# One of two channels of a long convolution done by three sums on pairs of chunks

### Which function is being tuned?

```python
# x: (128, 64, 1024); K: one filter of 1024 taps per channel, from 64 complex modes
dtA = (-exp(log_A_real) + 1j * A_imag) * dt[:, None]
K = 2.0 * einsum('hn,hnl->hl', Ct, exp(dtA[:, :, None] * arange(1024))).real
y = causal_convolution(x, K) + x * D[:, None]        # by FFT in the reference
u = y * (arange(1024) < length[:, None])[:, None, :]
scores = softmax(u @ router_weight.T + router_bias)  # 64 experts
topk_w, topk_idx = top_k(scores, 8)
out = x + u * topk_w.sum(-1) + w_dense @ expert_bias # w_dense: the 8 weights, else 0
```

### Which lines change?

The second channel of groups 1 to 30 is convolved on pairs of chunks. The even filter tiles (F) act on the sum of each pair of input chunks (`middle`); its negative is copied to the place of the even output chunks; differences of filter tiles then act on the even input chunks, added to the odd outputs (`odds`), and on the odd input chunks, added to the even outputs (`evens`), which the mask negates. Each of the three sums has 12 matmuls, where the two halves before had 12 and 24. The filter matmul gives 34 rows of 64 taps (the differences too) instead of 16. The input pairs are added on GpSimd, and their parts split on ScalarE and VectorE; the shared sum is copied by ScalarE. Another 512 KB of filter tiles is loaded per group. Group 0 and group 31 stay as they were.

```diff
+NK = 2 * NA + 2
+ROW = P + NK * NI
+STEPS = 11
...
         toeplitz = bass.AP(filters.tensor, filters.offset + 1, [[2 * ROW, H], [1, P], [ROW, 2], [1, L]])
+        difference = bass.AP(filters.tensor, filters.offset + 1 + P + L, [[2 * ROW, H], [1, P], [ROW, 2], [1, L]])
+        even_tiles = bass.AP(filters.tensor, filters.offset + 1,
+                             [[2 * ROW, H], [ROW, 2], [1, P], [2 * P, HALF], [1, P]])
...
-        toe = [sb(f"toe{i}", [P, 2, L], F32R) for i in range(4)]
+        toe = [sb(f"toe{i}", [P, 2, L], F32R) for i in range(2)]
+        toe_f = [sb(f"toe_f{i}", [P, 2, HALF, P], F32R) for i in range(2)]
+        toe_g = [sb(f"toe_g{i}", [P, 2, L], F32R) for i in range(2)]
+        pairs = sb("pairs", [P, HALF, B])
+        s_hi = sb("s_hi", [P, HALF, B], F32R)
+        s_lo = sb("s_lo", [P, HALF, B], F32R)
...
-            def load_toeplitz(g, k):
-                for j in range(2):
-                    slot = (2 * k + j) % 4
-                    if not (isinstance(g, int) and g < 2):
-                        sp.wait_ge(conv_half, 4 * g - 6 + 2 * j)
-                    if j == 0:
-                        sp.wait_ge(filter_written, 16 * g + 16)
-                    sp.dma_start(toe[slot][:, :, :].bitcast(F32), toeplitz[2 * g + j]).then_inc(toe_loaded[slot], 16)
+            def load_tiles(g, k):
+                if not (isinstance(g, int) and g < 2):
+                    sp.wait_ge(conv_half, 4 * g - 6)
+                sp.wait_ge(filter_written, 16 * g + 16)
+                sp.dma_start(toe[k % 2][:, :, :].bitcast(F32), toeplitz[2 * g]).then_inc(toe_loaded[k % 2], 16)
+                if paired(g):
+                    if not (isinstance(g, int) and g < 3):
+                        sp.wait_ge(middle_done, g - 2)
+                    for part in range(2):
+                        sp.dma_start(toe_f[k % 2][:, part, :, :].bitcast(F32), even_tiles[2 * g + 1][part])\
+                          .then_inc(f_loaded[k % 2], 16)
+                if not (isinstance(g, int) and g < 2):
+                    sp.wait_ge(conv_half, 4 * g - 4)
+                sp.dma_start(toe_g[k % 2][:, :, :].bitcast(F32), (difference if paired(g) else toeplitz)[2 * g + 1])\
+                  .then_inc(g_loaded[k % 2], 16)
...
             def group(g, it, k):
                 if there(g + 2):
                     sp.wait_ge(u_lo_ready, g + 1)
+                    if paired(g):
+                        sp.wait_ge(s_ready, g)
...
+            def add_pairs(g, it, k):
+                pool.wait_ge(u_loaded[k % 2], 32 * it + 16 * (k // 2) + 16)
+                if not (isinstance(g, int) and g < 2):
+                    pool.wait_ge(s_lo_ready, g - 1)
+                nc.gpsimd.tensor_tensor(pairs[:, :, :], us[k % 2][:, 0::2, 1, :], us[k % 2][:, 1::2, 1, :],
+                                        ALU.add).then_inc(s_ready, 1)
...
                     phases(it + 1)
                 if there(g - 2):
                     residual(g - 2, it, k - 2, 0)
+                if paired(g + 1):
+                    add_pairs(g + 1, it + (k + 1) // UNROLL, (k + 1) % UNROLL)
+                if there(g - 2):
                     residual(g - 2, it, k - 2, 1)
...
+            def split_pairs(g):
+                act.wait_ge(s_ready, g)
+                if not (isinstance(g, int) and g == 1):
+                    act.wait_ge(middle_done, g - 1)
+                nc.scalar.activation(s_hi[:, :, :], pairs[:, :, :], ACT.Copy).then_inc(s_hi_ready, 1)
+            def copy_middle(g):
+                act.wait_ge(middle_done, g)
+                act.wait_ge(z_half, 4 * g)
+                nc.scalar.activation(y[1][:, 0:HALF, :], y[1][:, HALF:NC, :], ACT.Copy, scale=-1.0)\
+                  .then_inc(copied, 1)
...
+                if paired(g):
+                    copy_middle(g)
                 if k == 2 and there(g + UNROLL - k):
                     tables(it + 1)
                 if there(g - 1):
...
                         ins = nc.scalar.activation(escore[:, j, :], token[:, j, :], ACT.Exp,
                                                    bias=neg_max[:, j:j + 1], accum_out=esum[:, j:j + 1])
                     ins.then_inc(exp_done, 1)
+                if paired(g + 1):
+                    split_pairs(g + 1)
                 if there(g + 2):
                     round_filter(g + 2)
...
+                if differences:
+                    dve.wait_ge(done, STEPS * nb + 10)
+                    nc.vector.tensor_tensor(tab_w[:, c0:c1, NA + 4:NK + 2], tab_w[:, c0:c1, 2:2 + NA],
+                                            tab_w[:, c0:c1, 0:NA], ALU.subtract).then_inc(done, 1)
...
+            def split_pairs(g):
+                dve.wait_ge(s_hi_ready, g)
+                nc.vector.tensor_tensor(s_lo[:, :, :], pairs[:, :, :], s_hi[:, :, :].bitcast(F32), ALU.subtract)\
+                  .then_inc(s_lo_ready, 1)
+            def masked_odds(g, k):
+                dve.wait_ge(conv_half, 4 * g + 3)
+                nc.vector.tensor_tensor(zs[k][:, 1::2, 1, :], y[1][:, HALF:NC, :], mask[:, 1::2, :], ALU.mult)\
+                  .then_inc(z_half, 1)
+            def masked_evens(g, k):
+                dve.wait_ge(conv_half, 4 * g + 4)
+                nc.vector.scalar_tensor_tensor(zs[k][:, 0::2, 1, :], y[1][:, 0:HALF, :], -1.0, mask[:, 0::2, :],
+                                               ALU.mult, ALU.mult).then_inc(z_half, 1)
...
                     low_weights(g - 2)
+                if paired(g):
+                    split_pairs(g)
                 masked(g, it, k, 0, 0)
...
-                masked(g, it, k, 1, 0)
+                if paired(g):
+                    masked_odds(g, k)
+                else:
+                    masked(g, it, k, 1, 0)
                 if there(g + 2):
                     add_skip(g + 2)
                 if tables_next and k == 0:
                     reduce_phases(it + 1, 0, HB, *steady, steps=(0, 1))
                 if tables_next and k == 1:
                     reduce_phases(it + 1, 0, HB, *steady, steps=(2, 3, 4))
-                masked(g, it, k, 1, 1)
+                if paired(g):
+                    masked_evens(g, k)
+                else:
+                    masked(g, it, k, 1, 1)
...
+            def terms(first, into, tile, hi, lo):
+                work = [(d, p) for d in range(HALF) for p in range(3)]
+                for n, (d, p) in enumerate(work):
+                    part, moving = ((0, hi), (0, lo), (1, hi))[p]
+                    ins = nc.tensor.matmul(into[:, d:HALF, :], tile(part, d), moving[:, 0:HALF - d, :],
+                                           start=first and n == 0, stop=n == len(work) - 1,
+                                           skip_group_check=not first)
+                return ins
+            def middle(g, it, k):
+                pe.wait_ge(f_loaded[k % 2], 64 * it + 32 * ((k + 1) // 2))
+                pe.wait_ge(s_lo_ready, g)
+                pe.wait_ge(z_half, 4 * g)
+                terms(True, y[1][:, HALF:NC, :], lambda part, d: toe_f[k % 2][:, part, d, :], s_hi, s_lo)\
+                  .then_inc(middle_done, 1)
+            def odds(g, it, k):
+                pe.wait_ge(g_loaded[k % 2], 32 * it + 16 * (k // 2) + 16)
+                pe.wait_ge(copied, g)
+                terms(False, y[1][:, HALF:NC, :], lambda part, d: toe_g[k % 2][:, part, (2 * d + 1) * P:(2 * d + 2) * P],
+                      u_hi[k % 2][:, 0::2, 1, :], u_lo[k % 2][:, 0::2, 1, :]).then_inc(conv_half, 1)
+            def evens(g, k):
+                terms(False, y[1][:, 0:HALF, :], lambda part, d: toe_g[k % 2][:, part, 2 * d * P:(2 * d + 1) * P],
+                      u_hi[k % 2][:, 1::2, 1, :], u_lo[k % 2][:, 1::2, 1, :]).then_inc(conv_half, 1)
...
                     bias(g - 2, 0)
+                if paired(g):
+                    middle(g, it, k)
                 convolve(g, it, k, 0, 1)
                 if there(g - 1):
                     tokens(g - 1)
                 if there(g - 2):
                     bias(g - 2, 1)
-                convolve(g, it, k, 1, 0)
+                if paired(g):
+                    odds(g, it, k)
+                else:
+                    convolve(g, it, k, 1, 0)
                 if there(g + 2):
                     filters_of(g + 2, it, k + 2)
-                convolve(g, it, k, 1, 1)
+                if paired(g):
+                    evens(g, k)
+                else:
+                    convolve(g, it, k, 1, 1)
                 if there(g - 1):
                     weights(g - 1)
```

More of the change, by code:

```diff
@@ L43 @@
 NJ = NI + 2 * NA
-ROW = P + L
+NK = 2 * NA + 2
+ROW = P + NK * NI
+STEPS = 11
 ROUND = 1.5 * 2.0 ** 23
@@ L112, in build @@
         dsk = sb("dsk", [P, H])
+        dsk_in = sb("dsk_in", [NK, H])
+        sign = sb("sign", [NK, 1])
         st = sb("st", [P, NJ])
@@ L132, in build @@
         tab_v = sb("tab_v", [P, HB, NI])
-        tab_w = sb("tab_w", [P, HB, NA])
-        k_parts = sb("k_parts", [NA, 2, 2, NI], F32R)
```

(104 more changed lines are left out.)

4 lines of the change are left out of this document (2 added, 2 removed).

### What does the profiler show before the change?

The page is one execution under the profiler, slowest core; times in us unless marked ns, Lnnn a source line. Parts: engine busy times, 40 slices in busy tenths (PEclk is TensorE's granted clock), DMA queues, the critical chain, the costliest instruction groups (busy, mean ns, idle before and its releaser), DMA issues.

```text
span 622.8 us, 10520 instructions
## 1 busy us (share of the span) xinstructions
PE 593.9 (95%) x3675; PEld 492.3 (79%) x3675; DVE 526.0 (84%) x932; ACT 156.0 (25%) x304; POOL 204.8 (33%) x114
## 2 busy tenths in 40 slices
PE   0699999999999999999999999999999999999996
PEld 0478888888888888888888888888888888888884
DVE  7895987899798988889878997989878998777875
ACT  4123322142202422213221431124222132222010
POOL 2250335313632135333253136421253332222334
PEclk9999999999999999999999999999999999999998
DMA  6477757787977777787777788767678877775943
GB/s 216 148 259 270 271 174 253 299 315 318 334 288 263 268 266 298 312 337 276 265 266 267 299 317 335 270 265 267 265 301 325 327 269 267 269 275 233 376 148 136
DMA packets 35940, 169.80 MB, mean 273 GB/s; under 512 B 5842, under 2 KB 6866, under 8 KB 23762
## 3 DMA queue, kind: packets, MB, share of 16 engines
q1 hardware_dynamic: 35922, 169.56, 72.3%
HBM read 135.40 MB, written 34.14 MB: 272 GB/s over the span
## 4 chain that ended last, share of the span: by engine, by line
PE 91%; DVE 6%; POOL 1%; issue 0%; DMA 0%; ACT 0%; DVEq 0%
PE y L956 66%; PE bank_t L970 9%; PE bias_p L1013 5%; PE bias_p L1015 5%; PE bank_s L921 2%; PE bank_s L1000 2%; PE bank_t L979 1%; PE bank_t L989 1%; DVE cx L516 1%; POOL ph_lo L318 1%; DVE ph L533 1%; DVE ph_int L531 1%; DVE mask L823 0%; DVE cx L510 0%; POOL ph L321 0%
## 5 line engine op out<-in xcount | busy, mean ns | idle before, releaser
L956 PE MATMUL y<-u_hi,toe 128*128 128x512 f32 (+3 forms) x1536 | 413.2, 345 | 0.9 <-DMA toe<-filters 0.9
L956 PEld LDWEIGHTS y<-u_hi,toe 128*128 128x128 f32 x1536 | 270.0, 189 | 27.2 <-DMA toe<-filters 1.3
L332 POOL TENSOR_TENSOR zs<-zs,xs 128x1024 f32<-128x1024 f32 x62 | 149.4, 2410 | 382.1 <-DVE zs L757 371.8
L956 PE MATMUL y<-u_lo,toe 128*128 128x512 f32 (+3 forms) x768 | 264.8, 353 | 0.0
L956 PEld LDWEIGHTS y<-u_lo,toe 128*128 128x128 f32 x768 | 144.8, 189 | 16.2
L699 DVE TENSOR_TENSOR zs<-y,mask 128x512 f32<-128x512 f32 x128 | 87.8, 687 | 71.8 <-PE y L956 71.8
L689 DVE TENSOR_TENSOR u_lo<-us,u_hi 128x2048 fp32r<-128x2048 f32 x32 | 76.4, 2387 | 0.0
L757 DVE TENSOR_TENSOR zs<-zs,bias_p 128x1024 f32<-128x1024 f32 x62 | 75.4, 1216 | 1.1
L748 DVE TENSOR_TENSOR zs<-zs,bank_s 128x1024 f32<-128x1024 f32 x62 | 74.9, 1209 | 0.5 <-PE bank_s L1000 0.5
L734 DVE TENSOR_TENSOR weight<-kept,rsum 128x256 f32<-128x256 f32 x31 | 73.6, 2375 | 1.1
L462 ACT ACTIVATE escore<-token,neg_max 128x64 f32<-128x64 f32 x62 | 21.2, 343 | 196.9 <-DVE neg_max L717 196.9
(11 more groups left out here) (131 smaller groups left out, 391.4 us busy)
## 6 DMA issues: line engine op xcount, KB each, us to landing
toe<-filters SPq DMA_DIRECT2D x63, 1024.0 KB, 7.3
us<-in_x_rev SPq DMA_DIRECT2D x32, 1024.0 KB, 13.7
xs<-in_x SPq DMA_DIRECT2D x32, 1024.0 KB, 11.9
out_dram<-zs SPq DMA_DIRECT2D x31, 1024.0 KB, 10.3
out_dram<-zs SPq DMA_DIRECT2D x2, 512.0 KB, 2.7
ebt<-in_expert_bias SPq DMA_DIRECT2D x1, 512.0 KB, 5.2
filters<-k_parts SPq DMA_DIRECT2D x32, 16.0 KB, 1.5
toe<-filters SPq DMA_DIRECT2D x1, 512.0 KB, 5.2
```

The lines of the kernel that those rows point to most:

```text
L332: nc.gpsimd.tensor_tensor(zs[k % 4][:, cs, :, :], zs[k % 4][:, cs, :, :], xs[k % 2][:, cs, :, :], ALU.add).then_inc(final, 1)
L956: ins = nc.tensor.matmul(y[j][:, lo:hi, :], toe[slot][:, part, d * P:(d + 1) * P], u[:, lo - d:hi - d, j, :], start=(n == 0), stop=(n == l ...
```

### What were the times without the change?

| what | value |
|---|---|
| profiled execution | 624.58 us, span 622.8 us |
| TensorE (PE) busy | 593.9 us, 95% |
| VectorE (DVE) busy | 526.0 us, 84% |
| ScalarE (ACT) busy | 156.0 us, 25% |
| GpSimd (POOL) busy | 204.8 us, 33% |
| DMA | 169.80 MB, queue 1 at 72.3% of 16 engines |
| chain that ended last, by engine | PE 91%, DVE 6% |
| one group in the steady loop | 18.20 us (VectorE's mask of the first channel's half 1 begins at 306.11, then at 324.31) |
| table building on VectorE, one in four groups | 2.95 us (286.62 to 289.57) |

### What was predicted before the run?

TensorE was taken to set the pace; its 0.9 us gain per group is eaten by waits for VectorE, and 3.3 us lost per four groups, seven times, makes 23 us: 646 us forecast, range 624 to 660.

### Did it help?

Slower: a run takes 6.7% more time than it did.

The changed kernel takes 666.57 us (median of four runs, 666.35 to 666.94) where the kernel before takes 624.51: a ratio of 1.0675, 95% interval 1.0656 to 1.0693. It is slower, as forecast, but by 42 us instead of 21.5, outside the stated range.

A forecast was written before the change was run, and what follows sets the result against it.

The forecast's parts named there:

- this wait: Before the weight transposes: TensorE waits about 0.8 us in every group for VectorE's weight product, which eats the gain.
- The gain on TensorE: Second channel: three sums of about 1.95 us replace 2.07 + 4.80 us, roughly 0.9 us less per group.
- the loss of a block of four groups: Waits before the logits in two phase groups plus the table-building group: 3.3 us per four groups, nothing won in between.
- The wait before the logits: In the two phase-reducing groups TensorE comes earlier and waits for the last mask: about 0.6 and 1.5 us.
- The table group: Group building tables: ScalarE's sines follow the shared sum's copy, VectorE has a 0.6 us split more; put at 1.2 us.
- seven equal blocks: Steady loop: the loss of 3.3 us in each four groups, taken seven times, 23 us.
- The strongest way to the other side: The 2.51 us product ends much sooner in its new place, TensorE stays gapless: about 600 us; faster given 0.13.

### Why the forecast had the side right and the size wrong

**The main cause.** The change takes some 0.9 us of matmuls per group from TensorE and takes them from the wrong place. From the mask of the first channel's second half to the weight transposes TensorE had 8.1 us of work before (the mask began at 306.11, the transposes at 314.21), and has 5.4 us now (291.56 to 296.93, where it begins to wait), because one of the three sums stands ahead of that half. VectorE's chain from that mask to the weight product takes 6.0 us in both kernels. Before, it ended 2.1 us ahead of the transposes; now TensorE waits for it in every group, 0.67 to 1.49 us in the steady loop. The runs show it: with GpSimd's second addition held back until the product was done (the hold), the product fell from 2.36 to 0.43 us, TensorE's wait before the transposes went almost entirely, and the changed kernel fell from 666.6 to 640.2 us. The same hold in the kernel before left its time at 624.4 us (ratio 0.9999, 0.9989 to 1.0008). That is 26 of the 42 us. The forecast had this wait, at 0.8 us a group set against a gain of 0.9; the 20 us that it missed lie elsewhere.

**What was right.** The gain on TensorE is eaten in every group: from transposes to transposes, 320.18 to 338.35 us, a group without phases or tables takes 18.17 us, of which 0.67 is the wait for the product; without the wait it would be 17.5 against 18.2, and with the product's wait taken away by the hold it took 17.26: 0.9 us less, as forecast. The last groups, which prepare no more tables, ran at 18.1 to 18.3 us each, neither gain nor loss. The two groups in which VectorE reduces phases and the one in which it builds tables (the table group) lose, as forecast.

**Where the sum failed.** The step that failed is the loss of a block of four groups. The forecast put it at 3.3 us; measured are 78.48 - 72.8 = 5.7 in one block, taken from VectorE's mask to the same mask four groups on, and 5.6 on the mean of six. Of the 2.3 us that it missed, 1.6 are the fall of the clock, which the sum did not have at all, and 0.6 the low weights. Its terms one by one:

- The wait before the logits was put at 0.6 and 1.5 us, from the end of the last mask. It was 0.88 and 1.81, because the logits also wait for the low weights (the low part of the expert weights), which VectorE makes after that mask (0.43 us): before, these ended only 0.14 us ahead of the logits (352.70 and 352.84), not 0.6. This wait is in the program of TensorE, and I had passed over it.
- The clock was not in the sum at all. After the wait of 1.81 us the granted clock stood at 0.5 and the work from the logits to the shared sum took 4.67 us instead of 3.04: 1.6 us in each of six blocks. TensorE had waited for nothing in the steady loop before, and nothing in that trace showed what a wait would do.
- The table group was put at 1.2 us. Its mask came 1.06 us after the end of the matmuls (313.12 to 314.18), so this was near; VectorE waits there 3.01 us for ScalarE's sines, which now follow the copy of the shared sum. Before, VectorE's product in this group ended only 0.46 us ahead of the transposes (295.55 and 296.01), not 2.1.

The sum also began too late. VectorE's first mask, of group 0, begins at 37.23 us instead of 34.13, and by the fourth group the kernel is 9.5 us behind (97.11 against 87.61): six blocks of 5.6 us and 9.5 us at the start, less 1.2 us at the end, are the 41.7 us between the spans. The clock falls at the start too, to 0.50 from 30 to 32 and from 50 to 52 us, behind waits of 1.68 us for filter tiles and 2.14 us for a mask; before, it stood at 1.00 there. What each costs was not isolated. The forecast had seven equal blocks and nothing for the start. (Its own sum, 624.5 and 23, would be 647.5 us; it named 646.)

**The strongest way to the other side** was that the product would end much sooner in its new place. It did not: it stood right behind the second mix as before, GpSimd's addition began on that same mix (294.83), and the product took 2.49 us (295.05 to 297.54).

**What stays open.** The clock can't be priced as a separate sum: the 1.6 us are read from the trace, and no run gave them back. Eight idle-filling matmuls before the logits kept the clock at 1.00 there and the kernel took 668.3 us: the table group got 0.65 us shorter, the next wait before the transposes grew from 1.49 to 2.44 us, and behind it the clock fell in four of six blocks. Moving the phase reductions away from between the masks removed the waits before the logits and brought only 3 us (663.8), since the tables then ran beside GpSimd's additions, 4.4 us instead of 2.0. With both that move and the hold the kernel took 635.5 us. In every one of these runs the table group stayed at 21.7 to 23.9 us from mask to mask in the steady loop, with other last waits: ScalarE's sines, the tables beside GpSimd, the store of an earlier group. Which of them would remain if the others were gone was not isolated, and so the last 11 us over the kernel before are not fully explained. That the place of the shared sum is what shortened TensorE's cover is read from the two traces; moving the shared sum behind the first channel's second half, with its copy behind the exponentials, took the waits before the transposes away and 14 us off (652.5 us), but put TensorE behind that copy, 2.48 us in the table group.

### What carries over to other kernels?

Before taking work from the engine that sets the pace, list for every wait of that engine how much of its own work stands between the event that starts the other engine's chain and the wait; a saving that falls in that stretch is worth at most the slack, and the row to read is the end of the other engine's chain against the start of the instruction that needs it. An operation far longer than its size lets expect (2.4 us for 256 elements, where one of 1,024 took 1.2) hides a wait of its own, which costs nothing until the slack goes. After taking one wait away, look for where the next instruction lands beside other engines: three of the five moves here gave back all or part of what they won, and only the trace said where.

### What did the runs show of the hardware?

- VectorE operations with both inputs in SBUF stretch while GpSimd adds: the product of 256 elements took 2.36 us on the mean beside the addition and 0.43 us without; the first table product took 1.98 us beside it and 0.69 us without. Operations that read one input from PSUM did not: the last mask took 0.68 us in both cases. The Trainium skill's page "SBUF — State Buffer" states in its section "SBUF: two separate sides" that of a VectorE operation with two SBUF inputs and a GpSimd operation that reads SBUF the one that starts first holds the shared port pair for its whole length, and the other blocks. These rows agree: the product began at 295.05, inside GpSimd's addition (294.83 to 297.26), and ended 0.28 us after it; in the run with the hold the same operation, in the same place of VectorE's order, took 1.9 us less. Two SBUF inputs are not the only case: with the hold, an operation of the phase reductions with a single SBUF input went from 0.56 to 2.38 us beside the addition.
- The granted clock fell to 0.5 after a wait of 1.81 us, and the stretch behind it took 1.6 us longer. So it did in each of the six blocks of the changed kernel. After waits of 2.44 and 2.46 us in another run it once held and once fell; the fall made a group of 18.12 us 1.4 us longer.
- Stores that VectorE waited for once in the changed kernel (0.42 us) mattered in the fastest form: with both moves VectorE waited up to 3.24 us for the store of the group four before.
